# Attention scores as three fp32r products, their parts made by ScalarE and VectorE, and a layer norm moved by a step

### What is the reference?

```python
proj = jnp.einsum('bpv,havn->bhapn', inputs, w_qkv)
q = proj[:, :, 0]
k = proj[:, :, 1]
...
scores = jnp.einsum('bhqn,bhkn->bhqk', q, k) * scale
attn = jax.nn.softmax(scores, axis=-1)
...
x = x + _L0_attn_ref(_layernorm(x, axis=-1), L0_attn_w_qkv, L0_attn_w_o)
x = x + _L0_xattn_ref(_layernorm(x, axis=-1), ctx_1024, L0_xattn_sim_alpha, L0_xattn_sim_beta)
```

### What was edited?

From pair 2 on, ScalarE copies q and k of a pair from PSUM into an fp32r tile (the high part), VectorE subtracts that tile from the same PSUM bank into a second fp32r tile (the low part), and the scores are the sum of three products of these parts. Pairs 0 and 1 stay as they were. The rounding stands in ScalarE's list behind the second exponential of a step and ahead of the second copy of transposed probabilities; VectorE's part stands behind the second reciprocal. The second norm's statistics of the first batch move from the end of step 9 to behind the maxima of step 10, its application behind them, and its transposes from the end of step 10 to behind the scores of step 11.

```diff
+        qk = sb("qk", [P, 2, 2 * S])
+        qkhi = sb("qkhi", [P, NQK, 2 * S], F32R)
+        qklo = sb("qklo", [P, NQK, 2 * S], F32R)
...
             for i in range(STEPS):
...
-                if i == 10:
-                    root(2)
...
                 normalise(2 * i)
+                if i == 10:
+                    root(2)
...
+            def round_qk(s):
+                act.wait_ge(proj_psum, s + 1)
+                if s >= NQK + 2:
+                    act.wait_ge(scores_ready, 2 * (s - NQK) + 2)
+                nc.scalar.activation(qkhi[:, s % NQK], proj_bank(s)[:, :], ACT.Copy).then_inc(qkhi_ready, 1)
...
                 if i < STEPS:
                     exponentials(2 * i + 1)
+                if i + 2 < STEPS:
+                    round_qk(i + 2)
                 if i >= 1:
                     copy_turned(2 * i - 1)
...
             def scores(s):
...
+                parts = [(qkhi[:, s % NQK], qkhi[:, s % NQK]), (qkhi[:, s % NQK], qklo[:, s % NQK]),
+                         (qklo[:, s % NQK], qkhi[:, s % NQK])] if s > 1 else [(qk[:, s], qk[:, s])]
                 for t in range(QT):
-                    for hh in range(2):
-                        u, r = 2 * s + hh, slice(hh * N, (hh + 1) * N)
-                        last = nc.tensor.matmul(bank_scores[u % NS][:, t * S:(t + 1) * S], qk[r, s % NQK, t * P:(t + 1) * P],
-                                                qk[r, s % NQK, S:2 * S], start=True, stop=True)
-                        if t == QT - 1:
-                            last.then_inc(scores_ready, 1)
+                    for k, (q_part, k_part) in enumerate(parts):
+                        for hh in range(2):
+                            u, r = 2 * s + hh, slice(hh * N, (hh + 1) * N)
+                            last = nc.tensor.matmul(bank_scores[u % NS][:, t * S:(t + 1) * S], q_part[r, t * P:(t + 1) * P],
+                                                    k_part[r, S:2 * S], start=(k == 0), stop=(k == len(parts) - 1))
+                            if t == QT - 1 and k == len(parts) - 1:
+                                last.then_inc(scores_ready, 1)
...
                 scores(i)
+                if i == 11:
+                    turn_tiles(2, xn)
...
-                if i == 10:
-                    turn_tiles(2, xn)
...
             def copy_qk(s):
-                dve.wait_ge(proj_psum, s + 1)
-                if s >= NQK:
-                    dve.wait_ge(scores_ready, 2 * (s - NQK) + 2)
-                nc.vector.tensor_copy(qk[:, s % NQK], proj_bank(s)[:, :]).then_inc(qk_ready, 1)
+
+                if s < 2:
+                    dve.wait_ge(proj_psum, s + 1)
+                    nc.vector.tensor_copy(qk[:, s], proj_bank(s)[:, :]).then_inc(qk_ready, 1)
+                    return
+                dve.wait_ge(qkhi_ready, s - 1)
+                nc.vector.tensor_tensor(qklo[:, s % NQK], proj_bank(s)[:, :], qkhi[:, s % NQK].bitcast(F32), ALU.subtract)\
+                    .then_inc(qk_ready, 1)
...
+
+            def cross_norm(b):
                 dve.wait_ge(x1_ready, b + 1)
                 layernorm_stats(2 + 2 * b, xr)
...
-                if i == 10:
-                    layernorm_apply(2, xr, xn)
...
+                if i == 10:
+                    cross_norm(0)
+                if i < STEPS:
+                    reciprocal(2 * i + 1)
+                if i == 9:
+                    residual(0)
+                if i == 10:
+                    layernorm_apply(2, xr, xn)
                 if i + 2 < STEPS:
                     copy_qk(i + 2)
...
-                if i < STEPS:
-                    reciprocal(2 * i + 1)
-                if i == 9:
-                    residual(0)
...
             residual(1)
+            cross_norm(1)
```

More of the change, by code:

```diff
@@ L77, in decoder_layer @@
         v = sb("v", [P, TT, H * N])
-        qk = sb("qk", [P, NQK, 2 * S])
+        qk = sb("qk", [P, 2, 2 * S])
+        qkhi = sb("qkhi", [P, NQK, 2 * S], F32R)
+        qklo = sb("qklo", [P, NQK, 2 * S], F32R)
         nmax = sb("nmax", [P, UNITS, QT])
@@ L174, in decoder_layer @@
         qk_ready = sem("qk_ready")
+        qkhi_ready = sem("qkhi_ready")
         scores_ready = sem("scores_ready")
```

### What did one profiled run look like?

How to read it: one execution, slowest core, us unless ns; L and a number is a source line. 1 busy time by engine, 2 the same in 40 slices (tenths; PEclk the granted TensorE clock), 3 DMA queues, 4 the chain that set the end, 5 groups by cost and what they waited for, 6 DMA issues and landing times.

```text
span 157.2 us, 3243 instructions
## 1 busy us (share of the span) xinstructions
PE 152.7 (97%) x1127; PEld 125.1 (80%) x1127; DVE 87.6 (56%) x262; ACT 87.3 (56%) x246; POOL 62.4 (40%) x112
## 2 busy tenths in 40 slices
PE   6999999999999999999999999999999999999994
PEld 6856666666778777566687988979999999999993
DVE  1467667676674377889677464558444435141112
ACT  3016776655676178588745639468834443535530
POOL 1526977778877245376924400106600100000000
DMA  4999411099000000000000000000000001000001
GB/s 108 239 263 353 111 71 67 30 310 271 0 0 0 4 0 0 0 0 4 2 0 0 4 2 0 4 0 0 0 4 0 0 4 33 0 0 6 0 0 33
DMA packets 15503, 7.57 MB, mean 48 GB/s; under 512 B 7256, under 2 KB 14464, under 8 KB 15488
## 3 DMA queue, kind: packets, MB, share of 16 engines
q1 hardware_dynamic: 15216, 7.24, 17.6%
q10 hardware_dynamic: 272, 0.13, 0.3%
HBM read 7.11 MB, written 0.26 MB: 47 GB/s over the span
## 4 chain that ended last, share of the span: by engine, by line
PE 92%; ACT 3%; DVE 2%; issue 1%; POOL 0%; ACTq 0%; POOLq 0%
PE bank L722 18%; PE bank L583 10%; PE bank L569 10%; PE bank L554 9%; PE bank L542 8%; PE bank L702 5%; PE bank L704 5%; PE bank L703 5%; PE bank L599 5%; PE bank L524 4%; PE bank L494 3%; PE bank L625 2%; PE bank L648 2%; PE bank L658 2%; ACT probs L389 2%
## 5 line engine op out<-in xcount | busy, mean ns | idle before, releaser
L389 ACT ACTIVATE probs<-bank,nmax 128x256 f32<-128x256 f32 x64 | 29.8, 475 | 20.3 <-DVE nmax L872 20.3
L293 POOL TENSOR_SCALAR probs<-probs,rden 128x256 f32<-128x256 f32 x64 | 29.8, 478 | 26.5 <-DVE rden L877 26.3
L439 ACT ACTIVATE hid<-bank,b1s 128x256 f32<-128x256 f32 x64 | 25.1, 476 | 18.8 <-PE bank L704 18.7
L722 PE MATMUL bank<-w,hid 128*128 128x128 f32 x256 | 31.2, 276 | 0.0
L722 PEld LDWEIGHTS bank<-w,hid 128*128 128x128 f32 x256 | 29.9, 192 | 0.6 <-issue 0.5
L872 DVE TENSOR_REDUCE nmax<-bank 128x2 f32<-128x512 f32 x32 | 20.6, 685 | 9.5 <-PE bank L554 9.4
L397 ACT ACTIVATE probsT<-bank 128x512 f32<-128x512 f32 x32 | 19.1, 597 | 10.6 <-PE bank L569 10.5
L1017 DVE SCALAR_TENSOR_TENSOR xr<-bank,wgt,xr 128x128 f32<-128x128 f32 x32 | 9.8, 347 | 19.6 <-PE bank L722 19.5
L569 PEld LDWEIGHTS bank<-ident,probs 128*128 128x128 f32 x128 | 14.5, 141 | 7.7 <-issue 5.9
L569 PE MATMUL bank<-ident,probs 128*128 128x128 f32 x128 | 20.1, 279 | 0.2
L702 PE MATMUL bank<-xThi,w1hi 128*128 128x256 f32 x64 | 19.7, 307 | 0.0
(11 more groups left out here) (95 smaller groups left out, 207.8 us busy)
## 6 DMA issues: line engine op xcount, KB each, us to landing
w1raw<-L_ffn_W SPq DMA_DIRECT2D x8, 256.0 KB, 3.5
w<-L_ffn_W SPq DMA_DIRECT2D x8, 256.0 KB, 4.6
wqkv<-L_attn_w_qkv SPq DMA_DIRECT2D x4, 256.0 KB, 4.6
wqkv<-L_attn_w_qkv SPq DMA_DIRECT2D x4, 128.0 KB, 3.6
ctx_sb<-ctx SPq DMA_DIRECT2D x1, 512.0 KB, 5.0
wo<-L_attn_w_o SPq DMA_DIRECT2D x1, 512.0 KB, 5.9
out<-xr SPq DMA_DIRECT2D x4, 64.0 KB, 1.5
xr<-x ACTq DMA_DIRECT2D x1, 128.0 KB, 2.8
```

Of the source, the lines that this page charges most:

```text
L293: last = nc.gpsimd.tensor_scalar(probs[:, u % NP, t], probs[:, u % NP, t], rden[:, u, t:t + 1], 1.0, ALU.mult, ALU.mult)
L389: last = nc.scalar.activation(probs[:, u % NP, t], bank_scores[u % NS][:, t * S:(t + 1) * S], ACT.Exp, bias=nmax[:, u, t:t + 1], accum_out ...
L439: last = nc.scalar.activation(hid[:, p % NHID, i], bank_hidden[p % 4][:, i * S:(i + 1) * S], ACT.Gelu, bias=b1s[:, c:c + 1])
L722: last = nc.tensor.matmul(expert_bank(n, g)[:, g * P:(g + 1) * P], hid[:, (2 * n + c // 2) % NHID, c % 2, g * P:(g + 1) * P], w2[:, e, c], ...
```

### What were the times without the change?

| quantity | value |
|---|---|
| time, median of three runs (lowest to highest) | 159.31 us (159.21 to 159.36) |
| the profiled execution: its own time, its span | 159.04 us, 157.2 us |
| granted TensorE clock, share of full speed | 1.0 |
| busy share of the span: TensorE, ScalarE, VectorE, GpSimd | 97%, 56%, 56%, 40% |
| chain that ended last: TensorE, ScalarE, VectorE | 92%, 3%, 2% |
| from one pair's scores to the next one's on TensorE: pairs 2 to 6 | 4.83 us each |
| the same, pairs 6 to 7, 7 to 8, 9 to 10, 10 to 11 | 4.58, 4.40, 4.41, 4.18 us |

### What happened to the run time?

The edit cost 1.8% of the run time.

| | before | after |
|---|---|---|
| time, median | 159.26 us | 161.61 us |
| ratio to before (95% interval) | | 1.0181 (1.0156 to 1.0206) |
| span of the profiled execution | 157.2 us | 159.7 us |
| busy share: TensorE, ScalarE, VectorE, GpSimd | 97%, 56%, 56%, 40% | 95%, 59%, 55%, 39% |

The account below looks back on a forecast made before the run. TensorE was taken to set the pace, except around pairs 12 and 13 (ScalarE and VectorE); 2.2 us gained against 2.5 us lost gave +0.3 to +0.4 us, so 159.7 us, range 158.0 to 161.8 us.

Parts of the forecast that it names:

- TensorE gains 0.16 us a pair: TensorE's scores: twelve paired fp32r products take 0.9 us instead of 1.06, saving 0.16 us a pair, 2.2 us over fourteen pairs.
- Rounding and copy close a circle of 4.5 us that binds pairs 9 and 10: ScalarE's copies, exponentials and rounding with TensorE's attention product and transposes: about 4.5 us, binding pairs 4.41 and 4.19 us apart.
- Pairs 2 to 5, 4.83 us apart, keep their gain: Early pairs 2 to 5: at 4.83 us apart, against a circle of about 4.5 us, they keep TensorE's gain.
- Around pairs 11 to 13 nearly every rounding lands on the path: Cross attention stretch, ScalarE also doing its exponentials and tanh: nearly every rounding delays; with pairs 9 and 10, 2.5 us lost.
- Moving the norm fills a wait and by itself takes nothing from TensorE: Second norm's move: fills one wait around pairs 9 to 13 and by itself removes nothing from TensorE.
- The sum: Whole kernel: TensorE's gain of 2.2 us against losses of 2.5 us, a net +0.3 to +0.4 us.

### Why was the prediction right and wrong?

The prediction was 159.7 us, slower by 0.4; measured were 161.6, slower by 2.35. The direction was right, though slower had been given a chance of 0.48 only, and the time lies in the range, 0.2 us from its upper end; the loss was taken far too small.

The main cause of the outcome: the ScalarE rounding and the VectorE subtraction, and in step 11 the moved norm with them, make TensorE wait in three stretches where these engines have no slack: the first two steps, step 11, and the cross attention's steps 12 and 13. The number that shows it: with the fp32r scores kept for pairs 4 to 10 alone, which touch none of the three, and the norm where it was, the kernel took 0.9926 of the time before, against 1.0181 for the whole change (1.015 by the medians).

- *TensorE gains 0.16 us a pair.* Right. The scores went from 1.06 to 0.91 us, and seven pairs without side effects brought TensorE 1.08 us ahead.
- *Rounding and copy close a circle of 4.5 us that binds pairs 9 and 10.* Wrong. Pairs 9 and 10 followed each other at 4.26 us, and with pairs 4 to 10 alone 10 and 11 at 4.03 us; TensorE still set that pace. The circle was added up from durations. In the chain after, the rounding and the copy behind it cost 0.49 and 0.50 us, not 0.6 each: the next operation of ScalarE begins before the one ahead of it ends (a rounding of 0.62 us from 18.88 us on, the copy from 19.36 us on). The Trainium skill states it on its page "ScalarE: Activation LUTs" (What ACT_TABLE_LOAD costs): ScalarE's operations in a row overlap by about 93 ns. The trace agrees roughly, with 100 to 150 ns at these copies and roundings. How much of the distance from 4.5 us to these 4.03 it makes up was not shown.
- *Pairs 2 to 5, 4.83 us apart, keep their gain.* This is the step that failed worst; it put the loss there at nothing. The equal distances hid that in the first two steps ScalarE and VectorE have less slack: on the chain after, exponentials, rounding, subtraction and maxima wait for each other in turn there, and TensorE for them. From pair 2 to pair 3 it took 6.07 us instead of 4.83, and by pair 3 1.39 us was lost; from pair 3 to pair 6 the gain was kept, at 4.67 us a pair. Rounding pair 2 earlier won back only 0.37 us of it, while leaving pairs 2 and 3 in float32, beside a kernel with pairs 2 to 10 in fp32r (157.78 and 159.61 us), took it away entirely.
- *Around pairs 11 to 13 nearly every rounding lands on the path.* The mechanism was right, its size too small. Steps 12 and 13 lost 1.65 us against the kernel before; with pairs 13 to 15 in float32 they lost nothing, and the ratio fell from 1.0181 to 1.0073 (from 1.015 to 1.008 by the medians). The prediction had set VectorE's subtraction ahead of the next maxima for the steady steps, but around 11 to 13 it counted ScalarE's rounding alone, and not that the subtraction of 0.69 us behind it holds up the maxima and VectorE's search for the largest similarity.
- *Moving the norm fills a wait and by itself takes nothing from TensorE.* Wrong. It takes no work away, but it makes TensorE wait: step 11 lost 1.24 us, 0.22 us of it the transposes that moved into it, the rest mostly the wait for the normalised rows (0.61 us ahead of the first transpose, and 0.78 us for the two transposes instead of 0.38). The norm's move alone, in the old kernel, cost 2 us (160.89 us in the profiled execution). Putting the norm back alone in the changed kernel won nothing, 1.0164: then subtraction and statistics delay the maxima instead, and the attention product waits 1.04 us. Only with both undone, the norm back and the pairs from 11 on in float32, did step 11 lose nothing.
- *The sum.* All waits were put at 2.5 us. By the start of pair 15's scores TensorE had gained 13 times 0.155, 2.0 us, and was 2.7 us late, so the losses came to 4.7 us. The waits that the profile lists for TensorE add up to 4.0 us, against 0.3 before, and 0.4 us more stands between the two transposes of the normalised rows; the rest of the 4.7 us is in no wait that the profile lists.

How the loss of step 11 divides between the norm's new place and the late subtraction stays open: the late subtraction with the norm put back cost 0.96 us there, the move without it, in the old order of VectorE's list, 2.3 us, and both together 1.24, so they don't add. Whether the place of the added work in the lists or its sheer amount makes the loss of the first two steps and of steps 12 and 13 stays open too: the runs that lost nothing there had neither. That no other order of the lists would carry pairs 2 and 3 or 11 to 15 in fp32r was not shown either; one other order was tried for the first pair alone.

### What carries over to other kernels?

A trade that takes 0.15 us from the engine that sets the pace and gives 0.5 and 0.7 us to two others pays only in steps where these two have that much slack: make the change there and leave the other steps as they were (here pairs 4 to 10: 0.9926 instead of 1.0181). The distance between steps in the middle of a pipeline says nothing about its first steps or about stretches with other work in between; read the waits of each of them by itself. And where two things delay the same wait, undoing one shows nothing: undo both, then one.

### What was not expected of the hardware?

VectorE's two small operations that apply the norm took 0.60 us together in the kernel before, with GpSimd idle, and 0.97 us on the chain after, where GpSimd normalised probabilities in the same 0.9 us. With the norm put back GpSimd was idle again, and they took 0.59 us; with the norm's move alone, in the old kernel, GpSimd was busy beside them, and they took 0.96 us. The Trainium skill says on its page "Advanced Engine Details and Errata" (Mode Summary) that VectorE's second SBUF port is shared with GpSimd, so that GpSimd's instructions and VectorE's in its two-port modes interfere with or block each other; the traces fit that, but no run took GpSimd's work alone away.
